# A transformer block on eight cores: two modulation vectors move behind the first key stacks

## The chip, the cores and the metric

The kernel runs as one program on the eight NeuronCores of a Trainium2 chip. Each core has a matmul engine (TensorE, PE in the rows), a vector engine (VectorE, DVE), an activation engine (ScalarE, ACT), a general engine (GpSimd, POOL) and a queue that only issues transfers (SyncE, SP). They run side by side and wait for one another on semaphores. The metric is the device time of the slowest of the eight cores, in microseconds (us).

## The reference

One block of a diffusion transformer, B = 4 sequences of S = 1024 tokens, C = 512 channels, 16 heads of 32 channels, a hidden layer of 2048, all in float32:

```python
mod = silu(c) @ ada_w.T + ada_b
shift_msa, scale_msa, gate_msa, shift_mlp, scale_mlp, gate_mlp = split(mod, 6)
h = layernorm(x) * (1 + scale_msa) + shift_msa
x = x + gate_msa * attention(h, padding_mask)      # q, k, v, softmax with a mask, projection
h = layernorm(x) * (1 + scale_mlp) + shift_mlp
x = x + gate_mlp * (gelu(h @ fc1_w.T + fc1_b) @ fc2_w.T + fc2_b)
```

Each of the six parts of `mod` is a product of a 512 x 512 slice of `ada_w` (1 MB) with the vector `silu(c)`.

## The kernel before, in words

Two cores share a sequence: each owns 512 queries and computes keys and values of all 1024 tokens. The kernel is written engine by engine. What an engine runs, and in which order, is the text of its function (`@block.sync`, `gpsimd`, `scalar`, `vector`, `tensor`); nothing reorders it, so an engine that waits holds up everything written after the wait. Constants at the top of the file place small jobs in slots `(head, kt)` of the attention loop.

**Opening (about the first fifth).** x is normalised, transposed and modulated. Values, and queries and keys of the first group of four heads (group 0), are computed as matmuls of split operands (a high and a low part, three products). Queries and keys of a group are then copied by transfers into *stacks* (`stack_q` and `stack_k`, `q_st<-q_hi`, `k_st<-k_lo` and the like): for each head, the high and low parts are laid one above another on the partitions, so that one matmul forms the whole product. Only SP issues transfers, all on one queue.

**Modulation vectors.** In the kernel's numbering vectors 0 and 1 (of the first layernorm) are formed early by matmuls. Vectors 2 to 5 come later; each is loaded as 128 x 2048 words, multiplied by `silu` and summed over rows. For 2 and 4, VectorE does both (`dotted`). For 3 (the scale of the second layernorm) and 5 (the gate of the MLP), GpSimd multiplies (`scaled_by_pool`, four instructions of 128 x 512 for a vector) and ScalarE sums (`sum_ada`, four ACTIVATEs with an accumulator each). The first user of these sums is VectorE in head 2 (`MODS_AT`), which adds a bias to all of them.

**Heads.** In the loop over 16 heads, `query_scores` (L1131) runs two heads ahead on s_tile, VectorE takes the maxima of its rows (L807), and the maxima go by transfer into two rows of the query stack (`load_max_rows`). `key_scores(i, kt)` (L1146, eight in a head, alternating between two banks) form the scores of keys by queries, ScalarE takes their exp (L641), `weigh` (L1160) multiplies with the values. A key score waits until the exp two before it is done. ScalarE also copies the weighted sums of the head before into `partial` (`copy_partial`, slot kt = 4, from head 1 on), and `weigh` of a head waits for that copy. GpSimd adds the eight exps of a head in three instructions (L477, L480, L483); ScalarE waits for the sum of head i - 2 before the first exp of head i. Ahead of the loop stand the query scores of heads 0 and 1, which fill in with value tiles and products of the next group (`query_scores(0, qt)` ... `piece(1, 1)`).

**Projection and MLP** follow the heads; they are not touched.

**Places.** `in_turn` lays tensors of different times over one region of memory. In `region_g` lie `sum_p`, `partial` and `attn`, and earlier, among others, `h_wide` and the mask. Before the change vector 3 goes to the second half of `ada_buf`, which the query and key stacks of group 1 later take, and vector 5 to `ada_late` in the place of `attn`.

Of the kernel before, what the change touches and what calls it, by code (L numbers as in the profile page):

```python
# [15 lines left out]
F32 = mybir.dt.float32  # L16
# [3 lines left out]
ACT = mybir.ActivationFunctionType  # L20
# [3 lines left out]
B, S, C = 4, 1024, 512  # L24
# [30 lines left out]
DIVIDE_AT = {0: 8, 1: 13}  # L55
GATES_AT = 3
MODS_AT = 2
QUERIES_AT = {g: i for i, (g, c) in FILL.items() if c == 0}
KEYS_AT = {g: i for i, (g, c) in FILL.items() if c == 2}
SCORE_SLOTS = {1: 1, 2: 2, 4: 3}  # L60
# [28 lines left out]
def block_kernel(nc, x, cond_t, mask, ada_t, ada, ada_b, wqk, qk_b, wv, v_b, wproj, proj_b, wfc1, fc1_b, wfc2, fc2_b, out):  # L89
# [4 lines left out]
    with ExitStack() as ctx:  # L94
# [6 lines left out]
        def in_turn(name, words, *layouts):  # L101

            made = []
            for layout in layouts:
# [23 lines left out]
            "region_f", 2 * TT * OWN, [("probs", [P, 2, TT, OWN], F32)],  # L128
            [("x_rest", [P, TT - QT, C], F32), ("xn", [P, TT, C], F32), ("wv_raw", [P, KT * C], F32)],
            [("u_hi", [P, 2, JT, OWN], F32R), ("u_lo", [P, 2, JT, OWN], F32R)])  # L130
        (sum_p, partial, attn), (wv_hi, wv_lo, silu_wide, h_wide, mask_u8, silu_cols, pick, bn6, mean_var), (before_attn, ada_late), (out_sb,) = in_turn(
            "region_g", (2 * PARTIALS + PARTIALS + G) * OWN,
            [("sum_p", [P, PARTIALS, 2, OWN], F32), ("partial", [P, PARTIALS, OWN], F32), ("attn", [P, G, OWN], F32)],
            [("wv_hi", [P, KT, C], F32R), ("wv_lo", [P, KT, C], F32R), ("silu_wide", [P, KT, P], F32), ("h_wide", [P, KT, N], F32), ("mask_u8", [P, S], U8),
             ("silu_cols", [P, KT, FIRST, HD], F32), ("pick", [P, FIRST], F32),
             ("bn6", [P, TT, 6], F32), ("mean_var", [P, TT, 2], F32)],
            [("before_attn", [P, 3 * PARTIALS, OWN], F32), ("ada_late", [P, KT, C], F32)],
            [("out_sb", [P, QT, C], F32)])
        (q_full, q_hi, q_lo, k_hi, k_lo, wqk_raw, wqk_hi, wqk_lo), (w2_hi0, w2_lo0, raw1) = in_turn(
            "region_h", 3 * OWN + 2 * S + 3 * 2 * KT * P,  # L140
# [63 lines left out]

        def ada_place(i):

            return ada_buf[:, i % 2, :, :] if i < 4 else (xn[:, 0:QT, :], ada_late[:, :, :])[i % 2]

        def v_place(t):
            return (big_banks[3], big_banks[2], big_banks[1], big_banks[0], pv_bank[:, :], fill_bank[:, :], st_bank[0][:, :], st_bank[1][:, :])[t]  # L210
# [57 lines left out]
        def _(sp):  # L268
# [5 lines left out]
            def load_ada(i):  # L274
                sp.dma_start(ada_place(i), ada_t[i] if i < FIRST else ada[i - FIRST]).then_inc(ada_loaded[i], 16)
# [55 lines left out]
            sp.wait_ge(piece_full, 2)  # L331
            sp.wait_ge(wqk_lo_ready, 2)
            load_wqk(1)
            load_ada(3)
            for h in range(HG):
                stack_q(0, h)
            sp.wait_ge(h_split, 2 * KT)
            load_ada(5)
            sp.wait_ge(rows_set, 2)
            sp.dma_start(k_st0[MASK_ROW:MASK_ROW + 1, 1:HG, :].bitcast(F32), k_st0[MASK_ROW:MASK_ROW + 1, 0:1, :].bitcast(F32).broadcast_to((1, HG - 1, S))).then_inc(rows_spread, 16)  # L340
            sp.dma_start(q_st0[MASK_ROW:MASK_ROW + 1, 1:HG, :].bitcast(F32), q_st0[MASK_ROW:MASK_ROW + 1, 0:1, :].bitcast(F32).broadcast_to((1, HG - 1, OWN))).then_inc(rows_spread, 16)
            for h in range(HG):
                stack_k(0, h)

            load_max_rows(0)
            sp.wait_ge(wqk_lo_ready, 4)
            load_wqk(2)

# [7 lines left out]
            for i in range(HEADS):  # L356
# [4 lines left out]
                if i == 0:  # L361
                    load_max_rows(1)

                    sp.wait_ge(ada_dotted, 2 * KT)
                    sp.wait_ge(ada_summed, KT)
                    sp.wait_ge(rows_spread, 2 * 16)
                    sp.dma_start(k_st1[MASK_ROW:ROWS, :, :].bitcast(F32), k_st0[MASK_ROW:ROWS, :, :].bitcast(F32)).then_inc(rows_copied, 16)
                    sp.dma_start(q_st1[MASK_ROW:MASK_ROW + 1, :, :].bitcast(F32), q_st0[MASK_ROW:MASK_ROW + 1, :, :].bitcast(F32)).then_inc(rows_copied, 16)
                    for h in range(HG):
                        stack_q(1, h)  # L370
# [53 lines left out]
        def _(pool):  # L424
# [29 lines left out]
            pool.wait_ge(silu_bc_ready, 1)  # L454
            pool.wait_ge(ada_dotted, 2 * KT)
            wqk_low(1)
            scaled_by_pool(3)
            scaled_by_pool(5)

            def low_weights(n, pieces):  # L460

# [47 lines left out]
        def _(act):  # L509
# [49 lines left out]
                cols = slice((c - 1) * N, c * N)  # L559
                nc.scalar.activation(k_hi[:, cols], piece_place(g, c), ACT.Identity, bias=qk_bias[:, g, 1:2]).then_inc(k_hi_ready, 1)  # L560

            def sum_ada(i, first, before):

                for f in range(first, KT):
                    col = i * KT + f
                    act.wait_ge(ada_scaled, before + f - first + 1)
                    nc.scalar.activation(ada_place(i)[:, f, :], ada_place(i)[:, f, :], ACT.Copy, accum_out=mod[:, col:col + 1]).then_inc(ada_summed, 1)

            def normalize_rest(half):
                for t in range(half * QT + 2, (half + 1) * QT):  # L570
# [22 lines left out]
            modulated(1)  # L593
            keys_high(0, 2)
            wqk_high(1)
            sum_ada(3, 0, 0)
            sum_ada(5, 0, KT)
            keys_high(1, 1)

            def copy_partial(i):  # L600
# [30 lines left out]
            for i in range(HEADS):  # L631
                for kt in range(TT):
                    act.wait_ge(st_full, TT * i + kt + 1)
                    if i == 0 and kt == 0:

                        act.wait_ge(ada_dotted, 2 * KT)
                    if i >= 2 and kt == 0:

                        act.wait_ge(pv_done, QUADS * (i - 1))
                        act.wait_ge(parts_summed, i - 1)  # L640
                    nc.scalar.activation(probs[:, i % 2, kt, :], st_bank[kt % 2][:, :], ACT.Exp).then_inc(exp_done, 1)  # L641
                    if kt == 2 and i - 1 in FILL and FILL[i - 1][1] == 0:

                        g = FILL[i - 1][0]
                        act.wait_ge(q_full_ready, g + 1)
                        for h in range(HG):
                            act.wait_ge(stack_loaded[h], 6 * 16 * g)
                        nc.scalar.activation(q_hi[:, :], q_full[:, :], ACT.Copy).then_inc(q_late_hi_ready, 1)
                    if kt == 4 and i >= 1:
                        copy_partial(i - 1)  # L650
                    if kt == 5 and i in FINISH_AT:
                        copy_denominators(FINISH_AT[i])
                    if kt == 7 and i in FINISH_AT:
                        copy_joined(FINISH_AT[i])
                    if kt == 0 and i in WEIGHTS_AT:
                        wqk_high(WEIGHTS_AT[i])
                    if (i, kt) in EARLY_AT:
                        early_high(*EARLY_AT[i, kt])
                if i in FILL and FILL[i][1]:
                    keys_high(*FILL[i])  # L660
# [828 lines left out]
```

## Time and profile before

| what | before |
|---|---|
| median of three runs (lowest to highest) | 327.43 us (325.57 to 338.64) |
| the profiled execution: its time | 325.79 us |
| its slowest core (core 5): span | 324.0 us |
| spans of all cores | 312.7 to 324.0 us |
| busy on core 5: PE, DVE, ACT, POOL | 92%, 62%, 48%, 59% |
| transfers on core 5 | 33.90 MB in 11109 packets |

The time of an execution contains the span of its slowest core, from its first to its last instruction, and 1.8 us around it. Rows of a timeline read: start, length, engine, source line, operation, what it writes from what it reads, shape, count, and in brackets the idle time of the engine before it with what ended it. The matmuls of one engine overlap in these rows, since their ends are modelled: one of 128x512 follows the other every 0.23 us at full clock, though each is shown as 0.39 us.

### The profile page before, as it was taken

The numbers are of one execution on the slowest core, as the hardware profiler recorded it, in microseconds if no ns is written. First come the engines' busy times: TensorE is split into PE (matmuls) and PEld (weight loads), VectorE is DVE, ScalarE is ACT, GpSimd is POOL, SyncE is SP. The second block draws the span as 40 slices with busy tenths as digits, with TensorE's granted clock in tenths as the row PEclk, the third lists the DMA queues.
The fourth block names the chain that finished last, engine by engine and source line by source line (L and its number), as shares of the span: only waits on it lengthen the run. The fifth ranks groups of instructions, "written<-read, shape, count | busy, mean of one in ns | idle before, by whom it ended". The sixth has DMA issues, their size and how long they took to land.

```text
span 324.0 us, 3949 instructions; the slowest of 8 cores (312.7 to 324.0 us)
## 1 busy us (share of the span) xinstructions
PE 297.3 (92%) x1387; PEld 188.1 (58%) x1387; DVE 199.7 (62%) x286; ACT 156.0 (48%) x274; POOL 190.5 (59%) x113
## 2 busy tenths in 40 slices
PE   1699990999999999999999999999799999999994
PEld 2267870776466543665344433423588888888883
DVE  5558880687788667667868869507618952502433
ACT  1485723305856666766676778933537304114000
POOL 5035028402898778999899979997004992500600
PEclk9999995799999999999999999999999999999999
DMA  6999998022451283007354540035100411000002
GB/s 154 307 297 233 318 221 162 19 67 48 120 135 65 64 198 98 3 17 166 91 151 166 154 144 1 0 127 207 56 2 0 130 57 76 0 0 2 0 32 97
DMA packets 11109, 33.90 MB, mean 105 GB/s; under 512 B 3497, under 2 KB 4033, under 8 KB 8783
## 3 DMA queue, kind: packets, MB, share of 16 engines
q1 hardware_dynamic: 11090, 33.65, 36.6%
q8 instruction: 11, 0.18, 0.2%
q14 instruction: 8, 0.07, 0.1%
HBM read 22.98 MB, written 1.09 MB: 74 GB/s over the span
## 4 chain that ended last, share of the span: by engine, by line
PE 82%; DMA 7%; DVE 4%; ACT 3%; POOL 2%; issue 1%; SPq 1%; DVEq 0%
PE s_tile L1409 13%; PE st_bank L1146 11%; PE s_tile L1131 10%; PE pv_bank L1160 9%; PE fill_bank L1093 7%; PE st_bank L1402 5%; DMA k_st<-k_lo 4%; PE s_tile L1402 3%; PE s_tile L1239 3%; DMA ada_buf<-in_ada_t 3%; PE s_tile L1111 3%; PE fill_bank L1402 3%; PE pv_bank L1402 3%; PE st_bank L1111 2%; PE fill_bank L1216 2%; POOL wv_lo L453 2%
## 5 line engine op out<-in xcount | busy, mean ns | idle before, releaser
L641 ACT ACTIVATE probs<-st_bank 128x512 f32<-128x512 f32 x128 | 74.5, 600 | 43.2 <-PE st_bank L1146 41.9
L807 DVE TENSOR_REDUCE neg_max<-s_tile 128x1 f32<-128x1024 f32 x64 | 76.6, 1218 | 27.7 <-PE s_tile L1131 27.5
L469 POOL TENSOR_TENSOR w_lo<-raw,w_hi 128x512 fp32r<-128x512 f32 x32 | 42.3, 1357 | 48.1 <-DVE w_hi L923 48.1
L1146 PE MATMUL st_bank<-q_st,k_st 99*128 99x512 f32 x128 | 57.1, 465 | 0.0
L477 POOL TENSOR_TENSOR sum_p<-probs 128x1024 f32<-128x1024 f32 x15 | 35.9, 2394 | 29.4 <-ACT probs L641 23.4
L1131 PE MATMUL s_tile<-k_st,q_st 97*128 97x512 f32 x128 | 41.9, 409 | 9.4 <-DMA k_st<-k_lo 8.4
L1146 PEld LDWEIGHTS st_bank<-q_st,k_st 99*128 99x128 f32 x128 | 23.9, 188 | 32.8 <-ACT probs L641 24.3
L480 POOL TENSOR_TENSOR sum_p<-sum_p,probs 128x1024 f32<-128x1024 f32 x15 | 38.4, 2562 | 1.2
L483 POOL TENSOR_TENSOR sum_p<-sum_p,probs 128x1024 f32<-128x1024 f32 x15 | 36.4, 2427 | 1.2
L1160 PE MATMUL pv_bank<-probs,v_tok 128*32 128x512 f32 x256 | 34.9, 603 | 0.5
L1131 PEld LDWEIGHTS s_tile<-k_st,q_st 97*128 97x128 f32 x128 | 24.1, 194 | 16.7 <-issue 11.4
L1409 PE MATMUL s_tile<-w_hi,u_lo 128*128 128x512 f32 x64 | 24.9, 389 | 0.0
L1409 PE MATMUL s_tile<-w_hi,u_hi 128*128 128x512 f32 x64 | 24.9, 389 | 0.0
L1409 PE MATMUL s_tile<-w_lo,u_hi 128*128 128x512 f32 x64 | 24.9, 389 | 0.0
L440 POOL TENSOR_TENSOR wqk_lo<-wqk_raw,wqk_hi 128x512 fp32r<-128x512 f32 x4 | 5.0, 1271 | 30.4 <-DVE xn L822 17.8
L923 DVE CAST w_hi<-raw 128x512 fp32r<-128x512 f32 x20 | 21.3, 1128 | 0.0
L701 ACT ACTIVATE u_hi<-st_bank,fc_bias 128x512 fp32r<-128x512 f32 x6 | 4.1, 691 | 29.2 <-PE st_bank L1402 29.2
L1039 DVE TENSOR_TENSOR u_lo<-st_bank,u_hi 128x512 fp32r<-128x512 f32 x6 | 4.0, 686 | 19.5 <-ACT st_bank L702 19.5
L1239 PE MATMUL s_tile<-w_proj,attn 128*128 128x512 f32 x28 | 13.8, 602 | 0.6 <-DVE attn L979 0.4
L1409 PEld LDWEIGHTS s_tile<-w_hi,u_hi 128*128 128x128 f32 x64 | 12.0, 188 | 2.5
L1409 PEld LDWEIGHTS s_tile<-w_lo,u_hi 128*128 128x128 f32 x64 | 12.0, 188 | 2.5
L1409 PEld LDWEIGHTS s_tile<-w_hi,u_lo 128*128 128x128 f32 x64 | 12.0, 188 | 2.4
(243 smaller groups left out, 550.2 us busy)
## 6 DMA issues: line engine op xcount, KB each, us to landing
raw<-in_wfc SPq DMA_DIRECT2D x8, 1024.0 KB, 5.1
k_st<-k_hi SPq DMA_DIRECT2D x32, 128.0 KB, 2.8
ada_buf<-in_ada_t SPq DMA_DIRECT2D x2, 1024.0 KB, 11.4
wqk_raw<-in_wqk SPq DMA_DIRECT2D x4, 512.0 KB, 9.1
ada_buf<-in_ada SPq DMA_DIRECT2D x2, 1024.0 KB, 18.8
q_st<-q_hi SPq DMA_DIRECT2D x32, 64.0 KB, 2.0
k_st<-k_lo SPq DMA_DIRECT2D x16, 128.0 KB, 3.1
x_own<-in_x SPq DMA_DIRECT2D x1, 1024.0 KB, 7.3
```

The lines of the kernel that those rows point to most:

```text
L469: nc.gpsimd.tensor_tensor(lo[:, cols], raw[:, cols], hi[:, cols].bitcast(F32), ALU.subtract).then_inc(mlp_lo_ready, 1)
L477: nc.gpsimd.tensor_tensor(even_odd, probs[:, i % 2, 0:2, :], probs[:, i % 2, 2:4, :], ALU.add).then_inc(first_added, 1)
L480: nc.gpsimd.tensor_tensor(even_odd, even_odd, probs[:, i % 2, 4:6, :], ALU.add).then_inc(second_added, 1)
L483: nc.gpsimd.tensor_tensor(even_odd, even_odd, probs[:, i % 2, 6:8, :], ALU.add).then_inc(parts_summed, 1)
L641: nc.scalar.activation(probs[:, i % 2, kt, :], st_bank[kt % 2][:, :], ACT.Exp).then_inc(exp_done, 1)
L807: nc.vector.tensor_reduce(neg_max[:, i, qt:qt + 1], s_tile[qt % 2][:, :], AX_X, ALU.max, negate=True).then_inc(max_ready, 1)
L1131: last = nc.tensor.matmul(s_tile[qt % 2][:, half * N:(half + 1) * N], q_st[buf][0:MAX_ROW, h, qt * P:(qt + 1) * P], k_st[buf][0:MAX_ROW, h ...
L1146: nc.tensor.matmul(st_bank[kt % 2][:, :], k_st[buf][0:ROWS, h, kt * P:(kt + 1) * P], q_st[buf][0:ROWS, h, :], start=True, stop=True).then_ ...
L1160: last = nc.tensor.matmul(pv_bank[j * HD:(j + 1) * HD, :], v_tok[:, kt, i * HD:(i + 1) * HD], probs[:, i % 2, kt, :], start=quad == 0, sto ...
L1239: last = nc.tensor.matmul(big_banks[t], attn[:, g, t * P:(t + 1) * P], w_proj[:, g, :], start=g == (1 if t < SEPARATE else 0), stop=g == G ...
L1402: last = nc.tensor.matmul(bank, w[c % 2][:, j, k, :], h[:, k, :], start=k == 0 and n == 0, stop=k == KT - 1 and n == TERMS - 1)
L1409: last = nc.tensor.matmul(big_banks[t], u[:, c % 2, j, t * P:(t + 1) * P], w[c % 2][:, j, :], start=c == 0 and j == 0 and n == 0, stop=c = ...
```

## The change

Vector 5 and vector 3 are loaded later, in another order, and to other places; GpSimd scales 5 before 3; ScalarE's eight sums leave the stretch ahead of the heads and go, one each, into eight slots behind an exp of heads 0 to 2. Vector 5 now goes to `ada_last`, in the place of `partial`, and vector 3 to `ada_late`, in the place of `attn`. The wait of the stacks of group 1 for ScalarE's sums of vector 3 is dropped, as that vector no longer lies in their place. A wait for the query mask (`mask_q_ready`) is added, as `ada_last` lies over the mask.

```diff
+SUM_AT = {(0, 1): 0, (0, 3): 1, (0, 5): 2, (0, 7): 3, (1, 6): 4, (2, 0): 5, (2, 1): 6, (2, 3): 7}
...
-            [("before_attn", [P, 3 * PARTIALS, OWN], F32), ("ada_late", [P, KT, C], F32)],
+            [("before_partial", [P, 2 * PARTIALS, OWN], F32), ("ada_last", [P, KT, C], F32), ("before_attn", [P, PARTIALS - KT, OWN], F32), ("ada_late", [P, KT, C], F32)],
...
-            return ada_buf[:, i % 2, :, :] if i < 4 else (xn[:, 0:QT, :], ada_late[:, :, :])[i % 2]
+            return ada_buf[:, i % 2, :, :] if i < 3 else (ada_late[:, :, :], xn[:, 0:QT, :], ada_last[:, :, :])[i - 3]
...
             load_wqk(1)
-            load_ada(3)
             for h in range(HG):
                 stack_q(0, h)
             sp.wait_ge(h_split, 2 * KT)
-            load_ada(5)
             sp.wait_ge(rows_set, 2)
...
             for h in range(HG):
                 stack_k(0, h)
+            sp.wait_ge(mask_q_ready, 1)
+            load_ada(5)
 
             load_max_rows(0)
+            load_ada(3)
             sp.wait_ge(wqk_lo_ready, 4)
             load_wqk(2)
...
-                    sp.wait_ge(ada_summed, KT)
...
             wqk_low(1)
+            scaled_by_pool(5)
             scaled_by_pool(3)
-            scaled_by_pool(5)
...
+            def sum_ada(n):
+
+                i, f = (5, 3)[n // KT], n % KT
+                col = i * KT + f
+                act.wait_ge(ada_scaled, n + 1)
+                nc.scalar.activation(ada_place(i)[:, f, :], ada_place(i)[:, f, :], ACT.Copy, accum_out=mod[:, col:col + 1]).then_inc(ada_summed, 1)
...
             wqk_high(1)
-            sum_ada(3, 0, 0)
-            sum_ada(5, 0, KT)
             keys_high(1, 1)
...
+                    if (i, kt) in SUM_AT:
+                        sum_ada(SUM_AT[i, kt])
```

On SP, from the load of the second query and key weights on, the order before was this (`ada_buf` here is vector 3, `ada_late` vector 5; of the stacks one head stands for four):

```order
L278 DMA wqk_raw<-in_wqk 128x1024
L275 DMA ada_buf<-in_ada 128x2048
L294 DMA q_st<-q_hi 32x512 x2
L294 DMA q_st<-q_lo 32x512
...
L275 DMA ada_late<-in_ada 128x2048
L340 DMA k_st<-k_st 1x3x1024
L341 DMA q_st<-q_st 1x3x512
L294 DMA k_st<-k_hi 32x1024 x2
L294 DMA k_st<-k_lo 32x1024
...
L322 DMA q_st<-max_rows 1x4x128 x2
L278 DMA wqk_raw<-in_wqk 128x1024
```

Both 1 MB loads stand ahead of the first key stack. In the changed kernel, the same stretch of SP (`ada_last` is vector 5, `ada_late` vector 3):

```order
L279 DMA wqk_raw<-in_wqk 128x1024
L295 DMA q_st<-q_hi 32x512 x2
L295 DMA q_st<-q_lo 32x512
...
L339 DMA k_st<-k_st 1x3x1024
L340 DMA q_st<-q_st 1x3x512
L295 DMA k_st<-k_hi 32x1024 x2
L295 DMA k_st<-k_lo 32x1024
...
L276 DMA ada_last<-in_ada 128x2048
L323 DMA q_st<-max_rows 1x4x128 x2
L276 DMA ada_late<-in_ada 128x2048
L279 DMA wqk_raw<-in_wqk 128x1024
```

Vector 5 is now issued behind the last key stack, and vector 3 behind the rows of maxima of head 0, which SP has to wait for.

On ScalarE, from the high parts of the second weights to the first exps of head 1, before (`probs<-st_bank` are the exps, `k_hi` keys of group 1):

```order
L548 ACTIVATE wqk_hi<-wqk_raw 128x512 x2
L567 ACTIVATE ada_buf,mod<-ada_buf 128x512 x4
L567 ACTIVATE ada_late,mod<-ada_late 128x512 x4
L560 ACTIVATE k_hi<-pv_bank,qk_bias 128x512
L641 ACTIVATE probs<-st_bank 128x512 x8
L560 ACTIVATE k_hi<-fill_bank,qk_bias 128x512
L641 ACTIVATE probs<-st_bank 128x512
```

And in the changed kernel, from the same instruction to the copy of head 0's weighted sums in head 1:

```order
L561 ACTIVATE k_hi<-pv_bank,qk_bias 128x512
L640 ACTIVATE probs<-st_bank 128x512 x2
L568 ACTIVATE ada_last,mod<-ada_last 128x512
...
L568 ACTIVATE ada_last,mod<-ada_last 128x512
L561 ACTIVATE k_hi<-fill_bank,qk_bias 128x512
L640 ACTIVATE probs<-st_bank 128x512
L549 ACTIVATE wqk_hi<-wqk_raw 128x512 x2
L640 ACTIVATE probs<-st_bank 128x512 x4
L605 ACTIVATE partial<-pv_bank 128x512
```

The four sums of vector 5 follow every second exp of head 0, the last of them directly ahead of the keys of group 1; the sums of vector 3 stand likewise in heads 1 and 2.

## Rows read from the trace of the kernel before

**Rows 1.** Spans of two cores, with their mean granted TensorE clock.

```profile
core 4: 312.7 us, clock 0.999
core 5: 324.0 us, clock 0.983
```

**Rows 2.** Timeline of PE, core 5, into the first query and key scores.

```profile
47.53 0.39 PE L1111 MATMUL fill_bank<-wv_lo,h_hi 128*128 128x512 f32 x1
56.32 1.19 PE L1131 MATMUL s_tile<-k_st,q_st 97*128 97x512 f32 x2 [8.40 <-DMA k_st<-k_lo]
...
74.03 0.63 PE L1146 MATMUL st_bank<-q_st,k_st 99*128 99x512 f32 x2
```

**Rows 3.** Stretches, core 5: busy time by engine, PEclk, DMA share, GB/s.

```profile
50.00:52.00 2.00, 0.00 (x0) 0.00 (x0) 0.00 (x0) 1.17 (x3) 2.00 (x3) 0.52 1.01 173
```

**Rows 4.** Timeline of SP's issues, core 5.

```profile
27.07 1.68 SPq L275 DMA_DIRECT2D ada_buf<-in_ada  x1
...
39.61 0.57 SPq L275 DMA_DIRECT2D ada_late<-in_ada  x1
...
44.47 0.57 SPq L294 DMA_DIRECT2D k_st<-k_lo  x1
```

**Rows 5.** Timeline of PE, core 4, the first query and key scores.

```profile
46.95 0.63 PE L1131 MATMUL s_tile<-k_st,q_st 97*128 97x512 f32 x2
...
62.76 0.63 PE L1146 MATMUL st_bank<-q_st,k_st 99*128 99x512 f32 x2
```

**Rows 6.** Timeline of PE, core 7, the last product ahead of the query scores.

```profile
48.93 0.39 PE L1111 MATMUL fill_bank<-wv_lo,h_hi 128*128 128x512 f32 x1
```

**Rows 7.** Timeline of SP's issues, core 4.

```profile
43.67 0.84 SPq L294 DMA_DIRECT2D k_st<-k_lo  x1
...
49.65 0.59 SPq L294 DMA_DIRECT2D k_st<-k_lo  x1
55.75 1.32 SPq L322 DMA_DIRECT2D q_st<-max_rows  x2
```

**Rows 8.** Issues of the page: count, KB each, median us from issue to landing.

```profile
raw<-in_wfc SPq DMA_DIRECT2D x8, 1024.0 KB, 5.1
...
xn<-in_ada SPq DMA_DIRECT2D x1, 1024.0 KB, 20.0
```

**Rows 9.** Timeline of ACT, core 5, one sum of vector 3.

```profile
50.33 0.63 ACT L567 ACTIVATE ada_buf<-ada_buf 128x512 f32<-128x512 f32 x1 [6.08 <-POOL ada_buf L447]
50.87 0.19 ACT L567 ACTIVATION_READ_ACCUMULATOR ada_buf<-ada_buf 128x1 f32 x1
```

**Rows 10.** Timeline of ACT, core 4, heads 1 and 2.

```profile
73.77 2.38 ACT L641 ACTIVATE probs<-st_bank 128x512 f32<-128x512 f32 x4
76.05 0.59 ACT L606 ACTIVATE partial<-pv_bank 128x512 f32<-128x512 f32 x1
...
78.32 1.79 ACT L641 ACTIVATE probs<-st_bank 128x512 f32<-128x512 f32 x3 [0.71 <-PE st_bank L1146]
```

**Rows 11.** Timeline of PE, core 4, the first `weigh` of head 1.

```profile
76.78 1.06 PE L1160 MATMUL pv_bank<-probs,v_tok 128*32 128x512 f32 x8
```

**Rows 12.** Timeline of POOL, core 5: products of vector 5.

```profile
55.41 4.98 POOL L447 TENSOR_TENSOR ada_late<-ada_late,silu_bc 128x512 f32<-128x512 f32 x4 [1.44 <-DMA ada_late<-in_ada]
```

**Rows 13.** Timeline of POOL, core 4: the last addition of head 0.

```profile
72.23 2.39 POOL L483 TENSOR_TENSOR sum_p<-sum_p,probs 128x1024 f32<-128x1024 f32 x1
```

**Rows 14.** Timeline of DVE, core 4, ahead of head 0's exps.

```profile
61.63 0.41 DVE L784 CAST q_hi<-q_full 128x512 fp32r<-128x512 f32 x1
62.07 0.69 DVE L789 TENSOR_TENSOR q_lo<-q_full,q_hi 128x512 fp32r<-128x512 f32 x1
63.21 0.75 DVE L797 SCALAR_TENSOR_TENSOR k_lo<-pv_bank,qk_bias,k_hi 128x512 fp32r<-128x512 f32 x1 [0.45 <-ACT k_hi L560]
```

**Rows 15.** Timelines of DVE and POOL, core 5, a query split beside POOL.

```profile
157.71 1.22 DVE L789 TENSOR_TENSOR q_lo<-q_full,q_hi 128x512 fp32r<-128x512 f32 x1 [0.50 <-ACT q_hi L648]
...
157.11 1.27 POOL L491 TENSOR_TENSOR x_own<-x_own,proj_bias 128x512 f32<-128x512 f32 x1
```

More of the change, by code:

```diff
@@ L130, in block_kernel @@
             [("u_hi", [P, 2, JT, OWN], F32R), ("u_lo", [P, 2, JT, OWN], F32R)])
-        (sum_p, partial, attn), (wv_hi, wv_lo, silu_wide, h_wide, mask_u8, silu_cols, pick, bn6, mean_var), (before_attn, ada_late), (out_sb,) = in_turn(
+        (sum_p, partial, attn), (wv_hi, wv_lo, silu_wide, h_wide, mask_u8, silu_cols, pick, bn6, mean_var), (before_partial, ada_last, before_attn, ada_late), (out_sb,) = in_turn(
             "region_g", (2 * PARTIALS + PARTIALS + G) * OWN,
@@ L560, in keys_high @@
                 nc.scalar.activation(k_hi[:, cols], piece_place(g, c), ACT.Identity, bias=qk_bias[:, g, 1:2]).then_inc(k_hi_ready, 1)
[L562 to L567, printed above, removed]
+            def sum_ada(n):
[3 more added lines that the diff above has]
+                nc.scalar.activation(ada_place(i)[:, f, :], ada_place(i)[:, f, :], ACT.Copy, accum_out=mod[:, col:col + 1]).then_inc(ada_summed, 1)
             def normalize_rest(half):
```

## The prediction

> **What bounds the kernel now.** I read the spans of the cores first, then TensorE's waits, then the timelines of the stretch ahead of the heads. TensorE is busy for 92% of the span, so the question is where it stands still. Of its waits after the opening one is long: on core 5 the last value product is issued at 47.53 us, and the first query score starts at 56.32, after 8.40 us of idling for the transfer `k_st<-k_lo` [rows 2]. That transfer is issued at 44.47 [rows 4], so it takes some 11.8 us. The load of vector 5 was issued ahead of it at 39.61, that of vector 3 at 27.07 [rows 4]; vector 5 is seen landed when GpSimd starts on it at 55.41 [rows 12], 0.9 us before the query score. The transfer engines are busy throughout, at 173 GB/s [rows 3]. Two vectors are 2.1 MB, or 12 us at that rate: the whole wait.
>
> The eight cores make an experiment of their own. On core 4 the same program issues the same stack transfer at 43.67 [rows 7], and its first query score runs at 46.95 with no idling before it [rows 5]: 3.3 us at most from issue to use, where little was queued ahead. What follows is nearly the same on each core. From the first key score to the end it is 312.7 - 62.76 = 249.9 us on core 4, and 324.0 - 74.03 = 250.0 on core 5 [rows 1, 2, 5]. From the first query score to the first key score core 4 needs 62.76 - 46.95 = 15.81 us, core 5 74.03 - 56.32 = 17.71 [rows 2, 5]. The 1.90 us between them are the clock: while core 5's TensorE idles, its granted clock falls, to a mean of 0.52 in 50 to 52 us, mostly the lower level of 1.2 GHz [rows 3]; core 4's mean is 0.999 [rows 1]. So the span is the moment of the first query score, plus 15.8, plus 249.9.
>
> **The change part by part.** *Loads taken from ahead of the stacks (gain).* Without a queue the first key stack lands about 3.3 us after the issue of its last part at 44.47, so by 47.8, and TensorE is free for it at 47.53 + 0.23 = 47.76. I take no wait. The query stacks, the other work ahead of the keys, stay where they were. On core 5 that gives 56.32 - 47.76 = 8.56 us, and with the clock 1.90 more, 10.5 in all. The upper bound is the same, since the value products end no earlier; the lower bound is a stack that still waits, for which I allow 1.5 us.
>
> The slowest core need not be core 5 then. Core 7 reaches the end of its value products last of the eight, at 48.93 + 0.23 = 49.16 [rows 6]. With 15.81 and 249.9 it would end at 314.9.
>
> *The sums in the slots (cost).* One sum takes 0.54 us to its accumulator read and 0.19 for that: 0.73 [rows 9]; eight make 5.8 us of ScalarE time. Both ends of the cost are nothing, where ScalarE idles between exps, and all 5.8. Most slots have room: an exp there begins when TensorE delivers, and the key score that needs it is the one after next. One place has none. In head 1 of core 4 four exps run without a gap from 73.77, then the copy of the partial sums ends at 76.64 [rows 10], and `weigh`, which waits for that copy, starts at 76.78 [rows 11]: TensorE is 0.14 us behind ScalarE. The fourth sum (slot (0, 7)) pushes this whole run by 0.73; about 0.14 to 0.25 of it is slack, so I take 0.5 us. The sums behind it are in slots where the exps wait for TensorE (0.71 us before 78.32 [rows 10]).
>
> *Wait of the sums for their data (no cost).* By core 4's clock vector 5 is issued at 49.65 + 0.59 = 50.3, behind the last key stack [rows 7]. A load of 1 MB in the quiet part of the program lands in 5.1 us [rows 8]; with the stacks ahead of it, say 56. Four products are 4.98 us [rows 12], the first is done at 57.3, and the first sum stands behind the second exp, which comes after the first key score at 62.76. Vector 3 is issued behind the maxima, at 55.75 + 1.32 = 57.1 [rows 7], lands near 62.2, and is scaled by 67.3; its first sum stands in slot (1, 6), near 77.
>
> *GpSimd, behind these loads.* It now reaches its additions of head 0 at 67.3, about when it did before: the three end at 74.62, each 2.4 [rows 13]. ScalarE needs them before the first exp of head 2, the second of the three from 78.32, thus at 78.9 [rows 10]: 4.3 us of room. No cost.
>
> *Queues moved past.* SP's maxima of head 0 now stand behind vector 5 in the queue: issued at 55.75, needed at 62.76, with vector 5 landed at 56. The weights of group 2 (512 KB) and the maxima of head 1 stand behind vector 3: issued near 57.5 and 61.7, landed near 65, and needed in head 1, past 71. The dropped wait and the added one for the mask cost or give nothing: both events lie long before their place.
>
> *Sum.* Core 7: 314.9 + 0.5 = 315.4 us of span, and 325.79 - 324.0 = 1.8 around it: **317.2 us**, 8.6 below the profiled execution, which is 0.5% below the median of 327.43.
>
> **The port of GpSimd and VectorE, weighed.** GpSimd's products now run beside VectorE's split of the queries of group 1, which stands on TensorE's path: `q_hi` 61.63 to 62.04, `q_lo` to 62.76, then `k_lo` at 63.21 after idling 0.45, and the maxima [rows 14]. Beside GpSimd such a `q_lo` took 1.22 us in place of 0.69 [rows 14, 15]. The Trainium skill, page "SBUF — State Buffer", section "Who interferes with whom", says that GpSimd and a VectorE instruction with two SBUF inputs, or in a two-port mode, lock each other out for a whole instruction. By that rule the trace agrees: GpSimd's instruction ends at 157.11 + 1.27 = 158.38 and `q_lo` 0.55 later, at 158.93 [rows 15]. By the rule the sum would be that of rival A, without it 317.2.
>
> **Rivals.** *A. GpSimd holds up the query split.* If GpSimd is at work at 61.6 to 62.8, the split is late by one product for the cast (up to 1.25) and by 0.53 or more for `q_lo`, less the idle 0.45: 1.2 to 1.9 us, all on TensorE's path. For: vector 3 is due at 62.2, within it. Against: vector 5 is scaled by about 61, and whichever begins first is not held up. Time: 318.4 to 319.1.
>
> *B. The stacks still wait.* Eight cores fill the memory at once, and core 4 may be lucky rather than free. For: its 3.3 us leave next to no margin at 47.76. Against: 2.1 MB are gone from the queue. A wait of 1.5 to 4 us, with up to 1.9 for the clock: 318.7 to 323.
>
> *C. The sums are exposed.* All 5.8 us on the path in place of 0.5: 322.5. For: TensorE follows ScalarE by 0.14 us in head 1. Against: ScalarE is busy for under half of the span.
>
> *D. Slower: vector 3 comes late, and GpSimd with it.* GpSimd runs in order, so its additions of head 0 wait for vector 3, and ScalarE waits for them at the first exp of head 2. The room of 4.3 us is gone when the load takes 5.1 + 4.3 = 9.4 us; from there each us costs one. At 20.0 us, as a 1 MB load took in the opening [rows 8], it costs 10.6: 327.8, above before. It decides at some 18 us. Against: the opening's load is gone by then.
>
> *E. The loads are no cause.* If the first stack is late of itself, nothing is gained, and the sums cost 0.5 to 5.8: 326 to 331. Core 4 speaks against it.
>
> **How the numbers follow.** Forecast 0.52, A 0.22, B 0.12, C 0.08, D 0.03, E 0.03. The predicted time is 317.2. The range goes down to 315 (core 5 or 0.5 us earlier sets the end: 47.76 + 15.81 + 249.9 + 1.8 = 315.3, no cost of sums), and up to 321.5, which takes in A and most of B. Two per cent, about what a measurement can tell here, is 6.5 us, or 320.9 of the median. Forecast and A lie below it, and half of B: 0.8 faster, 0.16 within, with C, D and part of E, 0.04 slower.
>
> **What would show it.** After: TensorE's idle time before its first query score at L1132 is gone or under 1 us on all cores, and no core's clock falls there; the spans lie within some 3 us of each other, in place of 11. From the first key score to the end some 250.4 us. In head 1 `weigh` comes some 0.5 us later after the first key score than 76.78 - 62.76 = 14.0. `q_lo` at 0.69 speaks for the forecast, 1.2 and more for A. The prediction is wrong if the stack transfer still takes over 6 us from its issue, if ScalarE is seen waiting for `ada_last`, or if the 250 us of the rest grow by over 2.

## The result, and the profile after

The changed kernel takes 316.85 us (median of 4 executions, 316.7 to 317.42). The kernel before, run beside it once more, takes 326.5 us, and the ratio is 0.974, with a 95% interval of 0.970 to 0.979. The ratios, here and in the experiments, leave out executions in a slower state (of the four before, the one at 338.64 us), while the medians are over all, so the two need not agree. Forecast were 317.2 us, in a range of 315.0 to 321.5, with a chance of 0.80 for faster by over 2%. The time came out. The way to it did not wholly: in the execution that was profiled, at 317.42 us the longest of the four, the core that ends last is another one, for a reason that the prediction had as its rival A.

The spans of the cores after (span, mean granted clock), against [rows 1]:

```profile
core 1: 314.6 us, clock 0.999
core 2: 314.8 us, clock 1.000
core 4: 313.2 us, clock 0.999
core 5: 314.4 us, clock 1.000
core 6: 315.6 us, clock 0.995
core 7: 314.4 us, clock 1.000
```

All eight lie within 2.4 us (cores 0 and 3 are at 313.8 and 313.7); before, it was 11.3. Core 6 is the last, and the only one whose clock is below 0.999. Core 5, which needed 324.0 us, now needs 314.4.

What core 5's TensorE does where it stood still for 8.40 us [rows 2] (timeline: start, length, engine and line, operation, what it writes from what it reads):

```profile
48.13 0.39 PE L1112 MATMUL fill_bank<-wv_hi,h_hi 128*128 128x512 f32 x1
48.36 0.39 PE L1112 MATMUL fill_bank<-wv_lo,h_hi 128*128 128x512 f32 x1
48.59 0.63 PE L1132 MATMUL s_tile<-k_st,q_st 97*128 97x512 f32 x2
49.05 0.39 PE L1112 MATMUL st_bank<-wv_hi,h_lo 128*128 128x512 f32 x1
```

The first query score (L1132) follows the last value product after 0.23 us, the pace of TensorE at full clock, with no bracket for idle time. So it is on all eight cores, at 47.4 to 49.1 us. SP's queue of the same core explains it:

```profile
44.06 1.18 SPq L295 DMA_DIRECT2D k_st<-k_hi  x2
45.29 0.57 SPq L295 DMA_DIRECT2D k_st<-k_lo  x1
...
50.87 0.58 SPq L295 DMA_DIRECT2D k_st<-k_lo  x1
51.49 0.57 SPq L276 DMA_DIRECT2D ada_last<-in_ada  x1
57.39 1.30 SPq L323 DMA_DIRECT2D q_st<-max_rows  x2
58.73 0.45 SPq L276 DMA_DIRECT2D ada_late<-in_ada  x1
```

The last part of the first stack is issued at 45.29 and has been used by 48.59, 3.3 us later at most; before, the same transfer took 11.8 us [rows 2, 4]. The two 1 MB loads now go out at 51.49 and 58.73.

From the first query score to the first key score every core needs 15.80 to 15.84 us, as core 4 did before, and no clock falls there. A head is counted below from its first key score to that of the next head. From the first key score of all to the end six of the eight cores need 249.92 to 250.0 us. The other two are core 1 (250.4) and core 6 (252.1). Core 6 shows this on VectorE, then GpSimd, then TensorE:

```profile
62.37 0.40 DVE L785 CAST q_hi<-q_full 128x512 fp32r<-128x512 f32 x1
62.80 1.81 DVE L790 TENSOR_TENSOR q_lo<-q_full,q_hi 128x512 fp32r<-128x512 f32 x1
64.54 0.74 DVE L798 SCALAR_TENSOR_TENSOR k_lo<-pv_bank,qk_bias,k_hi 128x512 fp32r<-128x512 f32 x1
65.20 1.21 DVE L808 TENSOR_REDUCE neg_max<-s_tile 128x1 f32<-128x1024 f32 x1
```

```profile
62.78 1.30 POOL L448 TENSOR_TENSOR ada_late<-ada_late,silu_bc 128x512 f32<-128x512 f32 x1 [1.79 <-DMA ada_late<-in_ada]
```

```profile
66.47 0.75 PE L1132 MATMUL s_tile<-k_st,q_st 97*128 97x512 f32 x2 [1.38 <-DVE neg_max L808]
```

Vector 3 lands at 62.7 us, and GpSimd's first product of it begins at 62.78, 0.02 us before `q_lo`. `q_lo` takes 1.81 us in place of 0.69 [rows 14], the maxima come late, and TensorE idles 1.38 us for them, where the other cores' idles 0.80, as on core 4:

```profile
65.62 0.74 PE L1132 MATMUL s_tile<-k_st,q_st 97*128 97x512 f32 x2 [0.81 <-DVE neg_max L808]
```

That 0.6 us is not all. Core 6 by stretches (columns: stretch, its length, then the busy time of TensorE, of its weight loads, of VectorE, ScalarE and GpSimd, each with its count of instructions, then the granted clock, the transfers' share and GB/s):

```profile
64.00:66.00 2.00, 1.09 (x4) 0.35 (x2) 2.00 (x3) 2.00 (x5) 2.00 (x3) 1.00 0.23 30
67.00:70.40 3.40, 3.40 (x9) 2.61 (x8) 1.68 (x2) 1.37 (x4) 2.41 (x2) 0.51 0.40 97
70.40:72.40 2.00, 2.00 (x9) 1.35 (x7) 1.23 (x1) 1.26 (x3) 1.27 (x2) 0.98 0.40 98
```

Behind the idle time the granted clock falls from 1.00 to 0.51, the lower level of 1.2 GHz, for 3.4 us with TensorE busy throughout. Head 0 takes 11.18 us on this core and 9.05 to 9.07 on the others: 2.1 us more. On core 4 the same two instructions met in the other order:

```profile
62.54 0.69 DVE L790 TENSOR_TENSOR q_lo<-q_full,q_hi 128x512 fp32r<-128x512 f32 x1
```

```profile
62.66 2.95 POOL L448 TENSOR_TENSOR ada_late<-ada_late,silu_bc 128x512 f32<-128x512 f32 x2 [1.99 <-DMA ada_late<-in_ada]
```

Here `q_lo` begins first and takes 0.69; GpSimd is the one held up (two products in 2.95 us, where four take 4.98 [rows 12]). The Trainium skill, page "SBUF — State Buffer", section "Who interferes with whom", has such a pair lock each other out for a whole instruction. The trace agrees: on core 6 `q_lo` ends at 64.61, 0.53 us behind GpSimd's product (62.78 + 1.30 = 64.08); alone it takes 0.69.

The sums in the slots show in head 1. On core 5, as in [rows 11] on core 4:

```profile
78.85 1.06 PE L1161 MATMUL pv_bank<-probs,v_tok 128*32 128x512 f32 x8
```

The first key score is at 64.42, so `weigh` comes 14.43 us behind it, where it came 14.02 behind it before: 0.41 later. Head 1 takes 7.18 us, where it took 6.78.

### The profile page after: what moved, and what is told of

The parts are those of the page before. It is cut to its first block, busy times and chain, and to the rows that moved or that the text cites. A ratio compares the mean times of both kernels' runs of the same rounds, so it can differ in the third digit from the quotient of the medians.

```text
span 315.6 us, 3950 instructions; the slowest of 8 cores (313.2 to 315.6 us)
## 1 busy us (share of the span) xinstructions
PE 297.0 (94%) x1387; PEld 187.9 (60%) x1387; DVE 200.2 (63%) x286; ACT 154.2 (49%) x274; POOL 191.3 (61%) x113
## 4 chain that ended last, share of the span: by engine, by line
PE 84%; DVE 5%; ACT 3%; DMA 3%; issue 2%; POOL 2%; SPq 0%; DVEq 0%
PE s_tile L1410 14%; PE st_bank L1147 11%; PE pv_bank L1161 9%; PE s_tile L1132 9%; PE fill_bank L1094 7%; PE st_bank L1403 5%; PE s_tile L1403 4%; PE s_tile L1240 3%; DMA ada_buf<-in_ada_t 3%; PE s_tile L1112 3%; PE fill_bank L1403 3%; PE pv_bank L1403 3%; PE fill_bank L1217 2%; PE st_bank L1112 2%; POOL wv_lo L454 2%
## 5 line engine op out<-in xcount | busy, mean ns | idle before, releaser
L1132 PE MATMUL s_tile<-k_st,q_st 97*128 97x512 f32 x128 | 41.2, 403 | 1.6 <-DVE neg_max L808 1.4
L1132 PEld LDWEIGHTS s_tile<-k_st,q_st 97*128 97x128 f32 x128 | 24.0, 192 | 8.5 <-issue 2.6
```

The source lines that it names most:

```text
L1132: last = nc.tensor.matmul(s_tile[qt % 2][:, half * N:(half + 1) * N], q_st[buf][0:MAX_ROW, h, qt * P:(qt + 1) * P], k_st[buf][0:MAX_ROW, h ...
```

## The experiments

The theory: the stall was the 2.1 MB of two loads ahead of the first key stacks; moving them away gives the whole gain; the sums had to move for it and cost some 0.4 us. Three doubts stand against it: that the order in one queue did it, not the bytes; that one of the two loads would have done; and that what is left, on core 6, is the clash of GpSimd's product with `q_lo` only by the look of it.

**1. The loads back ahead of the stacks, all else as in the change.**

```diff
             load_wqk(1)
+            load_ada(3)
...
             sp.wait_ge(rows_set, 2)
+            sp.wait_ge(mask_q_ready, 1)
+            load_ada(5)
...
-            sp.wait_ge(mask_q_ready, 1)
-            load_ada(5)
             load_max_rows(0)
-            load_ada(3)
```

> The change with the two loads put back ahead of the stacks (vector 3 ahead of the query stacks, vector 5 ahead of the key stacks), in the new places and with the sums in the slots. Theory (the loads ahead in the queue hold up the first key stack): the first query score starts at 50 to 56 us on most cores after 3 to 8 us of idling for k_st<-k_lo, the clock falls there, and the time is that of the kernel before, 325.5 to 327.5. Rival (ScalarE's sums ahead of the heads were what held the kernel): near 317. Rival (half and half): near 322.

Measured: 327.88 us, ratio to before 1.002 (0.998 to 1.006): the gain is gone. Core 7's TensorE waits even longer than core 5's did before:

```profile
47.52 0.39 PE L1112 MATMUL fill_bank<-wv_lo,h_hi 128*128 128x512 f32 x1
...
57.52 1.19 PE L1132 MATMUL s_tile<-k_st,q_st 97*128 97x512 f32 x2 [9.61 <-DMA k_st<-k_lo]
```

Seven cores idle 2.9 to 9.6 us here and their clocks fall for 6.8 to 10.2 us; core 4 has no idle time, as before. Head 1 takes 7.18 us. So without the loads' new place there is no gain, and of the new slots and places of the vectors by themselves the trace shows only a cost, the 0.4 us of head 1.

**2. The loads as in the change, the eight sums back ahead of the heads.**

```diff
-SUM_AT = {(0, 1): 0, (0, 3): 1, (0, 5): 2, (0, 7): 3, (1, 6): 4, (2, 0): 5, (2, 1): 6, (2, 3): 7}
+SUM_AT = {}
...
             wqk_high(1)
+            for n in range(2 * KT):
+                sum_ada(n)
             keys_high(1, 1)
```

> The change with its loads, but all eight sums ahead of the heads as before. Theory: the stacks come in time, the first query score at 47.4 to 49.1 without idling, as in the change. But ScalarE now waits ahead of the keys of group 1 for the products of vector 3, which end at 68 to 71 us where those keys were formed at 62.5 to 64: 5 to 7 us late, and TensorE idles behind it, with up to 2 us more for the clock. Time 322 to 326. Rival (where the sums stand is indifferent, the gain is all in the loads): 316.5 to 317.5.

Measured: 325.46 us, ratio 0.996 (0.994 to 0.999). The first query scores come with no idle time on all cores, and nearly all of it is given back in head 0. On core 2, ScalarE first, then TensorE, then the clock:

```profile
62.38 0.63 ACT L568 ACTIVATE ada_last<-ada_last 128x512 f32<-128x512 f32 x1 [0.54 <-POOL ada_last L448]
66.35 0.63 ACT L568 ACTIVATE ada_late<-ada_late 128x512 f32<-128x512 f32 x1 [3.25 <-POOL ada_late L448]
70.02 0.63 ACT L568 ACTIVATE ada_late<-ada_late 128x512 f32<-128x512 f32 x1 [0.50 <-POOL ada_late L448]
70.64 0.67 ACT L561 ACTIVATE k_hi<-pv_bank,qk_bias 128x512 fp32r<-128x512 f32 x1
71.21 1.07 ACT L642 ACTIVATE probs<-st_bank 128x512 f32<-128x512 f32 x2
```

```profile
71.85 0.79 PE L1149 MATMUL st_bank<-q_st,k_st 99*128 99x512 f32 x1 [6.52 <-ACT probs L642]
```

```profile
68.00:78.20 10.20, 5.71 (x13) 4.14 (x14) 4.24 (x4) 5.08 (x12) 3.69 (x3) 0.51 0.32 77
```

ScalarE stands in front of the sums until GpSimd has scaled vector 3; behind them, in ScalarE's order, stand `k_hi` and the first exps of head 0, at 70.64 in place of some 64. TensorE waits 6.52 us for the exp, and runs at the lower clock for 10.2 us. Head 0 takes 17.1 to 18.0 us. The sums' move is thus no ornament: without it the loads' move is worth about 1 us.

**3. Vector 3 early, ahead of the query stacks, and scaled first; only vector 5 behind the key stacks.**

```diff
             load_wqk(1)
+            load_ada(3)
...
             load_max_rows(0)
-            load_ada(3)
...
-            scaled_by_pool(5)
             scaled_by_pool(3)
+            scaled_by_pool(5)
...
-                act.wait_ge(ada_scaled, n + 1)
+                act.wait_ge(ada_scaled, n + KT + 1 if n < KT else n - KT + 1)
```

The last two lines only make ScalarE's sums wait for the products in their new order.

> The change with vector 3 loaded early again, ahead of the query stacks (to its new place), and scaled by GpSimd first; vector 5 stays behind the key stacks; sums in the same slots. Theory (bytes ahead of the stack count): one MB less than before is ahead, 4 to 5 us at the rates of before, so the wait for the stack, 0 to 8.4 us before, falls to 0 to 3.5 us; time 317 to 321. If only the load next ahead of the key stacks counts, no wait is left, GpSimd is done before VectorE splits the queries of group 1, and the time is 316 to 317.

Measured: 317.0 us, ratio 0.969 (0.964 to 0.973), as the change; one of the four executions, at 324.72 us, is not in the ratio and has no trace. `q_lo` takes 0.69 on every core, as GpSimd is through with vector 3 by then. Six cores do not idle ahead of their first query score, core 0 does for 0.17 us and core 7 for 1.29. By the median vector 5, the load next ahead of the stacks, was all that mattered; the idle time on two cores says that little is left in hand. Run 9 returns to this.

**4. The loads at about their old times (vector 5 at 38.8 to 40.3 us, vector 3 some 4.5 us earlier than before), but issued by ScalarE on its own queue.**

```diff
-            load_ada(5)
             load_max_rows(0)
-            load_ada(3)
...
                 values_high(k)
+            load_ada_by_act(3)
...
             modulated(1)
+            act.wait_ge(h_split, 2 * KT)
+            act.wait_ge(mask_q_ready, 1)
+            act.wait_ge(rows_set, 2)
+            load_ada_by_act(5)
             keys_high(0, 2)
```

> The two loads at about the times of before (vector 3 issued near 27 us, vector 5 near 39), but issued by ScalarE on its own queue; SP issues only the stacks. Theory 1 (it is the order in one queue): the stacks pass the loads, the first key stack comes within about 4 us of its issue, wait under 1.5 us, time 316.5 to 318.5. Theory 2 (it is the bytes, whatever the queue): the wait is as before, 3 to 8 us, time 323 to 327. Between: the two queues share the transfer engines half and half, wait 1 to 4 us, 318 to 322.

Measured: 324.91 us, ratio 0.994 (0.991 to 0.997). Core 4, its load of vector 5 on ScalarE's queue, its first stack on SP's, and TensorE:

```profile
38.84 0.34 ACTq L574 DMA_DIRECT2D ada_last<-in_ada  x1
```

```profile
44.25 0.71 SPq L295 DMA_DIRECT2D k_st<-k_lo  x1
```

```profile
54.91 1.19 PE L1137 MATMUL s_tile<-k_st,q_st 97*128 97x512 f32 x2 [7.22 <-DMA k_st<-k_lo]
```

Five cores still idle 2.9 to 7.2 us, three 0 to 0.6. On each of the eight the last part of the first stack lands behind vector 5, by 0.8 to 3.4 us; in the kernel before, on one queue, it was 0.7 to 2.8. A queue of its own does not let 128 KB past a 1 MB load that was issued 5 us earlier: it is the bytes under way, and only in a small part, if at all, the order in SP's queue.

**5. GpSimd waits for the query split before it scales vector 3.**

```diff
             scaled_by_pool(5)
+            pool.wait_ge(q_lo_ready, 2)
             scaled_by_pool(3)
```

> The change with one wait more: GpSimd starts on vector 3 only when VectorE has split the queries of group 1 (q_lo done). Theory A (on core 6 of the changed kernel a product of vector 3 began 0.02 us ahead of q_lo, held it for 1.81 us in place of 0.69, and with the clock cost 2.1 us): q_lo is 0.69 on all cores, head 0 takes 9.05 to 9.07 us on all cores, no clock falls; spans 313 to 315, time 316.3 to 316.8. GpSimd's additions of head 0 begin up to 2 us later and cost nothing or 0.4 on a core. Rival (the 2.1 us have another cause): some core still shows a head 0 of over 10 us.

Measured: 316.96 us, ratio 0.968 (0.964 to 0.973). On core 6, the core of the clash:

```profile
62.55 0.69 DVE L791 TENSOR_TENSOR q_lo<-q_full,q_hi 128x512 fp32r<-128x512 f32 x1
```

```profile
63.32 1.29 POOL L448 TENSOR_TENSOR ada_late<-ada_late,silu_bc 128x512 f32<-128x512 f32 x1 [2.55 <-DVE q_lo L791]
```

`q_lo` takes 0.69 and head 0 9.05 to 9.07 us on all eight cores, and in none of the four executions is a core's mean clock below 0.998. That the clash, and with it the fall of the clock in head 0, hangs on GpSimd's product this run alone does not show, as a trace of the change can be without a clash too (run 10); the next run makes it happen. The median does not move, though: the last core is then one that comes late to its first query score (core 5, at 49.16, with a span of 315.0).

**6. The clash made to happen on every core: the last product of vector 5 waits until VectorE has written the rows of maxima of head 1, just ahead of the split.**

```diff
                     pool.wait_ge(ada_loaded[i], 16)
+                    if (i, f) == (5, KT - 1):
+                        pool.wait_ge(rows_ready, 2)
```

> The change with the last product of vector 5 held until VectorE has written the rows of head 1, so that it begins about when the split of the queries of group 1 does. Theory A: it wins the port on most cores, q_lo takes 1.5 to 1.9 us there in place of 0.69, TensorE idles 1.2 to 1.5 us for the maxima in place of 0.8, and head 0 takes 9.6 to 9.8 us where the clock holds and 11 to 11.3 where it falls as on core 6; time 317.3 if it holds, 318.5 to 319.2 if it falls. Rival (no lock between them): q_lo 0.69 on all cores, time 316.9.

Measured: 318.32 us, ratio 0.972 (0.968 to 0.976). `q_lo` takes 1.67 us on all eight cores. Cores 0 and 3, TensorE behind it:

```profile
66.51 0.73 PE L1134 MATMUL s_tile<-k_st,q_st 97*128 97x512 f32 x2 [1.23 <-DVE neg_max L810]
```

```profile
66.42 0.73 PE L1134 MATMUL s_tile<-k_st,q_st 97*128 97x512 f32 x2 [1.24 <-DVE neg_max L810]
```

and the clock of each from 67 to 70 us, core 0 first:

```profile
67.00:70.00 3.00, 3.00 (x10) 2.31 (x9) 1.72 (x2) 1.38 (x4) 3.00 (x4) 0.61 0.36 88
```

```profile
67.00:70.00 3.00, 3.00 (x14) 2.45 (x13) 2.34 (x3) 1.71 (x5) 3.00 (x3) 1.00 0.35 88
```

The same idle time, and on core 0 the clock falls, on core 3 not. Head 0 takes 9.48 to 9.49 us on cores 3, 6 and 7 and 11.01 to 11.04 on the other five. So the clash hangs on when GpSimd's product begins. It costs 0.43 us by itself, and the fall of the clock, where it comes, 1.53 more. What decides whether it comes stays open.

**7. Other slots for the first four sums.**

```diff
-SUM_AT = {(0, 1): 0, (0, 3): 1, (0, 5): 2, (0, 7): 3, (1, 6): 4, (2, 0): 5, (2, 1): 6, (2, 3): 7}
+SUM_AT = {(0, 1): 0, (0, 2): 1, (0, 4): 2, (0, 6): 3, (1, 6): 4, (2, 0): 5, (2, 1): 6, (2, 3): 7}
```

> The change with the sums of vector 5 in slots (0, 1), (0, 2), (0, 4) and (0, 6) in place of (0, 1), (0, 3), (0, 5) and (0, 7): behind exps that are followed by idle time of ScalarE. Theory (the sum in (0, 7) pushes the run of exps into head 1 and costs the 0.40 us that head 1 grew by): head 1 takes 6.78 to 6.80 us as before in place of 7.18, head 0 9.05 to 9.10, and the time falls by 0.4, to 316.4. Rival (the cost comes from the sums in heads 1 and 2, or head 1 grew by GpSimd's lateness): head 1 stays at 7.2.

Measured: 316.82 us, ratio 0.967 (0.962 to 0.972). On core 0 (first key score at 65.00):

```profile
79.01 1.07 PE L1161 MATMUL pv_bank<-probs,v_tok 128*32 128x512 f32 x8
```

`weigh` is back at 14.01 us behind the first key score, and head 1 at 6.78 to 6.92 on all cores: the 0.4 us came from the slots in head 0. The run moves three sums at once; that it was the fourth, in slot (0, 7), rests on ScalarE's rows: in the change it is busy without a gap from that sum (73.23 on core 5) to the copy of the partial sums (78.11), and here it idles 0.23 us ahead of an exp between the sum (72.36) and the copy (78.27). On four cores head 2 is longer instead, 9.41 to 9.81 us in place of 9.25. Cores 5 and 6 have the clash here (`q_lo` 1.77 and 1.76, head 0 at 11.15 and 11.11), and core 6 sets the span with 315.5, so the time shows nothing of it.

**8. Runs 5 and 7 together.**

> e4 and e6 together: GpSimd waits for the split ahead of vector 3, and the sums of vector 5 are in the other slots. Theory: head 0 9.05 to 9.10 and head 1 6.78 to 6.80 on all cores, spans 312.8 to 314.7, time 316.0 to 316.4, 0.5 to 0.8 below the change. Rival (the end is set elsewhere): as the change, 316.9.

Measured: 316.75 us, ratio 0.968 (0.964 to 0.973). Head 0 takes 9.05 to 9.21, head 1 6.78 to 7.06. In the profiled execution core 3 is last with 316.0: it reached its first query score only at 50.67, and needed 249.52 from its first key score. On cores 0, 4, 6 and 7 head 2 takes 9.5 to 10.0 us in place of 9.25, the cores whose GpSimd begins on vector 3 latest, 1.2 to 1.5 us behind the first key score. The repairs are worth what runs 5 and 7 said, and the spread of the cores' arrival at the heads, 47.7 to 50.7, hides it.

**9. Runs 3 and 7 together (vector 3 early, other slots).**

> Vector 3 is loaded early and scaled first, only vector 5 comes behind the key stacks, and the sums of head 0 are in slots 1, 2, 4 and 6 in place of 1, 3, 5 and 7. If the two costs that the runs have shown are all there are (a product of GpSimd beside the query split: head 0 at 11.1 us and a clock fall; the fourth sum: head 1 at 7.18 in place of 6.78): q_lo 0.69 on every core, head 0 at 9.05 and head 1 at 6.78 on every core, no clock fall after the first query score, first key score to end 249.5 to 249.6, spans at most 314.5, time 316.2 to 316.6 where no core waits ahead of its first query score. If the early load of vector 3 can still hold up a key stack, as on core 7 of the run with that edit alone (1.45 us), one core is late by that and the time is 316.5 to 317.5.

Measured: 318.69 us, ratio 0.971 (0.967 to 0.976); two of its six executions, at 321.97 and 322.42 us, are in the median and not in the ratio. In the profiled execution core 0 stands still ahead of its first query score:

```profile
47.35 0.39 PE L1112 MATMUL fill_bank<-wv_lo,h_hi 128*128 128x512 f32 x1
50.06 0.70 PE L1132 MATMUL s_tile<-k_st,q_st 97*128 97x512 f32 x2 [2.33 <-DMA k_st<-k_lo]
```

Here from the first key score to the end all cores need 249.5 to 250.0, where 249.5 to 249.6 was expected, and on core 0, as the expectation's other branch had it, the stack comes late. Another of its executions, at 320.0 us, has core 3 at 318.2 with a clock of 0.989; it has no trace. With one load early, the key stacks come at the edge: of the sixteen cores traced in runs 3 and 9 three waited, of the sixteen in the two traces of the change none. That is what speaks for moving vector 3 as well; the ratios don't show it.

**10. The changed kernel again.**

> The changed kernel once more, on the chip of the run beside it. If it is chance which cores have a product of GpSimd beside q_lo: another set of cores than core 6 alone shows head 0 at 11.1 us and a clock fall, those on which vector 3 lands within some tenths of a us of q_lo's start (about 62.6 to 63.2 us), and the others 9.05. If core 6 is special, it alone again. Time 316.3 to 317.4 in both; 0.3 to 0.6 above the run beside it by the first theory of that one, no difference by the second.

Measured: 317.53 us, ratio 0.970 (0.967 to 0.974). Core 6 is last again, at 315.8, but not for the clash (`q_lo` 0.69, head 0 9.05). Vector 3 landed at 66.9 on this core:

```profile
66.97 5.04 POOL L448 TENSOR_TENSOR ada_late<-ada_late,silu_bc 128x512 f32<-128x512 f32 x4 [3.44 <-DMA ada_late<-in_ada]
71.97 2.39 POOL L478 TENSOR_TENSOR sum_p<-probs 128x1024 f32<-128x1024 f32 x1
...
79.24 2.39 POOL L478 TENSOR_TENSOR sum_p<-probs 128x1024 f32<-128x1024 f32 x1
```

```profile
79.75 2.44 DVE L872 TENSOR_TENSOR wqk_lo<-wqk_raw,wqk_hi 128x512 fp32r<-128x512 f32 x1
```

```profile
82.84 0.70 PE L1132 MATMUL s_tile<-k_st,q_st 97*128 97x512 f32 x2 [0.77 <-DVE max_rows L816]
```

The additions of head 0 begin at 71.97, where GpSimd began them at 69.48 on core 7 of this run. No exp waits for them. Instead the first addition of head 1 begins at 79.24, 0.51 us ahead of VectorE's `wqk_lo`, which takes 2.44 us (1.52 on core 7); the rows of maxima behind it come late, and TensorE idles 0.77 us. Head 2 takes 10.18 us in place of 9.25. So which core is disturbed, and by which of the two, changes from run to run, with the moment at which vector 3 lands (62.6 to 66.9 us). In five of the ten executions of the change in both series some core, not always the same, had a mean clock of 0.995, that of core 6 in the profile of the clash.

**11. Three repairs together: vector 3 loaded right behind vector 5, run 5's wait, run 7's slots.**

```diff
+            load_ada(3)
             load_max_rows(0)
-            load_ada(3)
...
             scaled_by_pool(5)
+            pool.wait_ge(q_lo_ready, 2)
             scaled_by_pool(3)
```

> Three repairs together: vector 3 is loaded right behind vector 5, ahead of the maxima of head 0, GpSimd scales it only once the query split is past, and the sums of head 0 are in slots 1, 2, 4 and 6. If the costs seen are the collision, the late GpSimd and the fourth sum: vector 3 lands by 62, its products run from 63.5 to 68.5 on every core, q_lo 0.69, head 0 9.05, head 1 6.78, heads 2 and 3 9.25 and 9.07, first key score to end 249.5 to 249.6 on every core, no clock fall behind the first query score, spans at most 314.5, time 316.0 to 316.5. If the two rows of maxima of head 0 now come late behind 2 MB, head 0 begins later: the first key score comes over 15.85 us after the first query score, by up to some 2 us, and the time is 317 to 319.

Measured: 317.35 us, ratio 0.971 (0.967 to 0.975). The profiled execution is the fastest of all that were traced, 315.8 us: head 1 takes 6.77 to 6.79 and head 2 9.25 to 9.26 on every core, so neither a late GpSimd nor the fourth sum is left, and the rows of maxima come in time. Yet head 0 takes 9.27 to 9.41 on cores 1, 5 and 6, where it is now the cast that is held up, by the last product of vector 5 (core 6):

```profile
62.78 1.31 DVE L786 CAST q_hi<-q_full 128x512 fp32r<-128x512 f32 x1
```

```profile
58.76 5.04 POOL L448 TENSOR_TENSOR ada_last<-ada_last,silu_bc 128x512 f32<-128x512 f32 x4 [9.31 <-DMA ada_last<-in_ada]
```

Vector 5 lands at 54.8 to 58.8 us, and on these three, where it lands last, its products reach into the split. Five of the other six executions are at 316.9 to 317.4 (the sixth, at 340.12, is not in the ratio), with a clock of 0.992 to 0.995 on one or two cores each; they have no trace, so that this is the same clash is only argued. No kernel tried is faster than the change by more than these measurements can tell.

## Why the prediction was right, and where it was not

*The stall (right in time and place, wrong in its bytes).* Its 8.56 us on core 5 went whole, and its clock term of 1.90 with it; no stack waited in the traces of the change, so rival B fell there, and with run 1 rival E. Core 5's first query score moved from 56.32 to 48.59, not to 47.76, as its value products themselves ended 0.8 us later in this execution. What failed is "Two vectors are 2.1 MB, or 12 us at that rate: the whole wait". In the trace before, vector 3 lands on core 5 18.7 us after its issue, at 45.8, only 1.3 us after the last part of the first stack was issued; and run 3, with vector 3 early again, takes 317.0 us. What the stack stood behind was vector 5, landed by 55.41 [rows 12].

*The sums (right in place, a little too dear).* Forecast 0.5, measured 0.40 to 0.41, in head 1 and at `weigh` as named; run 7 puts it on the slots of head 0. Rival C falls.

*The rest behind the first key score (mis-sized).* Forecast 250.4, measured 249.92 to 250.0 on undisturbed cores. With 0.40 added it should be 250.3; the end, from the start of the last matmul to the last instruction, is 0.35 us shorter (4.17 in place of 4.52 on core 4), all of it behind VectorE's last instruction, with the last store. Run 1, with the loads ahead of the stacks, ends its cores 4 and 5 at 250.07 and 249.94 too, so it does not come from the loads' place. What it does come from was not settled.

*The slowest core (wrong).* The step that failed is "the slowest core": the sum took the core that comes last to its first query score, and left all that happens between the cores' arrival and the end equal. By the profile after that core is core 2: 49.08 + 15.80 + 249.92 = 314.8. Core 6 comes 1.4 us earlier, at 47.67, and ends last with 47.67 + 15.84 + 252.1 = 315.6, as rival A, given 0.22, strikes it. The forecast was 315.4 for the span: the two errors, 0.6 too much for an undisturbed last core and nothing for a disturbed one, nearly cancel, and that the span came within 0.2 us of the forecast is luck. This is the profiled execution; the other three of the change, at 316.7 to 316.97 us, have spans of 314.9 to 315.2 and no trace.

*Rival A (right in kind, mis-sized).* The prediction priced it at 1.2 to 1.9 us and added it to the last core. Its terms do not give that range: a held-up `q_lo` alone, 0.53 less the idle 0.45, is 0.1, the cast alone is 0.8, and 1.2 and more takes both. In no trace of the change were both held up. In run 6 only `q_lo` was, by 0.98 us (1.67 in place of 0.69); VectorE's idle time ahead of `k_lo`, 0.45 on the cores without a clash, takes up about half of it, and 0.43 reaches TensorE. With the fall of the clock, which the prediction charged only to the long stall, it is 2.0 to 2.1. And it strikes single cores, those on which vector 3 lands within tenths of a us of `q_lo`, so that an early core can take it for little: core 6 had 1.4 us in hand.

*GpSimd behind the loads (wrong in a small way).* "No cost" rested on 4.3 us of room at the first exp of head 2, and no exp waited. GpSimd's lateness came out elsewhere: the first addition of head 1, begun late, met VectorE's `wqk_lo`, for 0.42 us in head 2 on core 1 of the first profile and 0.92 on core 6 of run 10. The prediction looked at who waits for GpSimd, not at whom it meets when it is late. Rival D, in which ScalarE waits for GpSimd, did not occur: vector 3 took 4.9 to 7.6 us from its issue, near the 5.1 of the quiet loads [rows 8] and below the 9.4 at which its room ends.

## What to carry to other kernels

When a small transfer on the critical path takes several times its usual time, count the bytes that were issued ahead of it and are under way; issue those behind it, and expect little from a second queue (here 0.6%). Before moving such a load, look for the in-order engine that works on its data, and move that work behind whatever it would hold up. When the longest stall is gone from a program on many cores, the last core is set by small chances on each, so list the meetings of engines whose time depends on when a transfer lands, and price them on each core's own reserve.

## What the runs showed of the hardware

The granted clock after idle time was not the same for the same idle time. In run 6, 1.23 us of idling on core 0 was followed by half clock and 1.24 us on core 3 was not; ahead of the first query score of core 0 in run 9, 2.33 us were not either, nor 2.81 on core 2 of the kernel before.

A clash of GpSimd and VectorE went by 0.02 us: with GpSimd first (core 6 of the change, 62.78 against 62.80) `q_lo` took 1.81 us; with `q_lo` first by 0.12 us (core 4), or by 0.01 (core 2 of run 10, 62.85 against 62.86), it took 0.69.
